# Attention in four double-width units instead of eight, with small VectorE operands in PSUM and extra transposes early on TensorE

## Chip, cores and metric

The kernel runs on the 8 cores of one Trainium2 chip. Every core computes two of the sixteen batch rows, with the same program and no exchange between cores. The metric is the device time of the slowest core, in microseconds. Before the change it is 132.47 us (median of three runs, 131.65 to 132.49).

## What is computed

The reference is one transformer-like layer: cross attention with 32 query heads of width 32 over 8 key/value heads, and a feed-forward with an inhibitory sign on the last fifth of its inputs.

```
x = x + xattn(layernorm(x), ctx, ctx)      # Q = x Wq + bq; K, V = ctx Wk + bk, ctx Wv + bv
    # scores = Q K / sqrt(32) per head, softmax over the 128 keys, y = w V, then y Wo + bo
x = x + scale * ([x_exc, -4 x_inh] @ kernel)   # of layernorm(x) again
```

Shapes: x and ctx are 16 x 128 x 1024, Wq and Wo 1024 x 1024, Wk and Wv 1024 x 256, the feed-forward weight 1024 x 1024.

## The kernel before

The program is written by hand for five engines. Each engine has a list of steps (`LOADS` for the DMA queue of SP, `POOL_STEPS`, `ACT_STEPS`, `DVE_STEPS`, `PE_STEPS`), and a loop runs the list in that order. Nothing reorders the steps; semaphores alone say when a step may start.

A core holds `NB = 2` batch rows of 128 tokens. The stages on TensorE are:

1. Warm-up: `N_WARM` transposes of the identity, before any data is there (L762).
2. Keys and values: `kv_chunk(k)` for eight chunks of 128 input channels (L617 for K, L628 for V), into the four banks of `s_all`. `transpose_x(b, r)` (L641) turns the normalised x of a batch row.
3. Queries: `q_head(m, k0, k1)` for m of 0 to 7 (L653), three fp32r products per chunk of channels, into `bank_a` and `bank_b` in turn. One q_head is 24 matmuls.
4. Attention in units. A unit is `(j, pair, b)`: four key heads (one group of 32 partitions each), two of the four query heads of each, one batch row; there are eight. `scores(n, half)` (L674) makes 4 x 256 score columns in two of the banks of `s_all`, `key_max(n)` (L494, L497) takes maxima of 32 x 32 blocks on VectorE, `turn_max(n)` (L685) transposes them on TensorE, `spread_max(n)` (L504 neg_max, L507 neg_hi, L509 neg_part, L514 mx) makes the negative maximum in two parts on VectorE, `add_max(n)` (L695) adds it to the scores on TensorE, `exps(n)` (L395) is the exponential on ScalarE into `pt`. `attend(n)` (L705 values, L708 sums of ones) follows on TensorE into `bank_y[n % 2]`. Then `inverse(n)` (L521, L524, L526) and `y_norm(n)` (L533) on VectorE, `y_out(n)` (L400) on ScalarE and `y_lo(n)` (L286) on VectorE or GpSimd split the result into two fp32r parts. Units alternate between two halves of `s_all`, two `bank_y`, two `yn` and two `pt`.
5. Output projection: `project(p, k0, k1)` (L724) for eight parts of 512 columns, then `x2_add` (L542) on VectorE.
6. Second layer norm, `transpose_x2` (L739), feed-forward `ffn` (L755), `ffn_out` (L570), store.

fp32 data from HBM (`raw`, seven slots) is split into a high part by ScalarE (`split_hi`, L372) and a low part (`split_lo`, L281) by VectorE or by GpSimd. Chunks 0 and 1 are the two pieces of the first K/V chunk, 2 to 8 the other seven, 9 to 16 are Wq, 17 to 24 Wo. A slot is loaded again only when its low part is made, and q_head(m) waits for the low part of chunk 9 + m. GpSimd also adds `bo` to x (L346), computes the inverse standard deviations (L341) and issues the load of the feed-forward weight (L350).

The unit loop's waits that matter here: `turn_max(n)` needs `block_max`; `add_max(n)` needs `mx`; `exps(n)` needs `add_max(n)`; `scores(n)` needs the exponentials of the unit that last used its half of `s_all`; `project` needs the low part of y of the unit it reads.

Of the kernel before, what the change touches and what calls it, by code (L numbers as in the profile page):

```python
# [60 lines left out]
LOADS = (
    ("raw", 0), ("x", 0), ("raw", 1), ("raw", 2), ("raw", 3), ("raw", 4), ("x", 1), ("raw", 5), ("raw", 6),
    ("raw", 7), ("raw", 8), ("const", 0), ("raw", 9), ("raw", 10), ("raw", 11), ("raw", 12), ("raw", 13),
# [28 lines left out]
    ("v_out", 1), ("split_lo", 11), ("split_lo", 12), ("split_lo", 13), ("make_scale",), ("key_max", 0),
    ("split_lo", 14), ("spread_max", 0), ("key_max", 1), ("spread_max", 1), ("inverse", 0), ("y_norm", 0),
    ("key_max", 2), ("split_lo", 17), ("key_max", 3), ("spread_max", 2), ("split_lo", 20), ("inverse", 1),
    ("y_norm", 1), ("inverse", 2), ("spread_max", 3), ("key_max", 4), ("y_lo", 1), ("y_norm", 2),
    ("split_lo", 23), ("spread_max", 4), ("inverse", 3), ("key_max", 5), ("y_norm", 3), ("x2_add", 0),
# [726 lines left out]
```

## Time and profile before

| | us |
|---|---|
| median of three runs | 132.47 |
| profiled execution, device time | 132.19 |
| its span on the slowest core (7) | 130.4 |
| spans of all cores | 127.3 to 130.4 |
| TensorE matmul busy | 113.6 (87%), 752 instructions |
| TensorE weight loads busy | 84.1 (65%) |
| VectorE busy | 86.4 (66%), 146 instructions |
| ScalarE busy | 45.3 (35%), 62 instructions |
| GpSimd busy | 36.8 (28%), 36 instructions |
| chain that ended last | TensorE 60%, VectorE 23%, DMA 6%, issue 5%, ScalarE 3% |

The span is from the first to the last instruction of a core; the device time has 1.8 us more around it. Busy time of matmuls is an upper figure, since they are pipelined and their ends are modelled: what one costs in a dense run is read better from the distance between the starts of groups, which the chain of work that ended last also shows. PE stands for TensorE, PEld for its weight loads, DVE for VectorE, ACT for ScalarE, POOL for GpSimd.

### The profile page before, as it was taken

How to read it: one execution, taken by the hardware profiler on the slowest of the kernel's cores; microseconds unless marked ns; L12 is line 12 of the kernel's file. 1: busy time of each engine (PE TensorE's matmuls, PEld its weight loads, DVE VectorE, ACT ScalarE, POOL GpSimd, SP SyncE). 2: the span in 40 equal slices, each digit the busy share in tenths (PEclk: the TensorE clock that was granted, in tenths of full speed). 3: DMA queues.
4: the chain of work that ended last, by engine and by line, in shares of the span. 5: the costliest groups of instructions: out<-in, count | busy, mean ns of one | idle time of the engine just before them, and what ended most of it. 6: DMA issues, size and time to landing. Idle time of an engine off the chain costs nothing.

```text
span 130.4 us, 1933 instructions; the slowest of 8 cores (127.3 to 130.4 us)
## 1 busy us (share of the span) xinstructions
PE 113.6 (87%) x752; PEld 84.1 (65%) x752; DVE 86.4 (66%) x146; ACT 45.3 (35%) x62; POOL 36.8 (28%) x36
## 2 busy tenths in 40 slices
PE   5938999999999699839997609999999999899992
PEld 5927997999789376825476206375756888545461
DVE  1267679773479848994199997498796757661422
ACT  3124594735245187703914104031554100303000
POOL 6010651440002509946972980002000001010000
PEclk9995599999999999975699995599999999999999
DMA  4999999999854130792000039400000000002222
GB/s 96 191 288 305 328 289 349 329 314 320 292 167 161 39 124 0 200 216 74 0 0 0 5 116 404 123 0 0 0 0 5 0 0 0 0 3 80 85 81 80
DMA packets 5945, 16.51 MB, mean 127 GB/s; under 512 B 560, under 2 KB 1072, under 8 KB 5936
## 3 DMA queue, kind: packets, MB, share of 16 engines
q1 hardware_dynamic: 4896, 14.29, 35.9%
q0 software_dynamic: 1040, 2.10, 5.3%
q8 instruction: 6, 0.10, 0.3%
q14 instruction: 3, 0.02, 0.1%
HBM read 14.29 MB, written 1.05 MB: 118 GB/s over the span
## 4 chain that ended last, share of the span: by engine, by line
PE 60%; DVE 23%; DMA 6%; issue 5%; ACT 3%; SPq 1%
PE s_all L755 10%; PE bank_a L724 9%; PE bank_b L724 9%; PE bank_a L653 7%; DMA raw<-kvx 6%; PE s_all L674 5%; DVE block_max L494 4%; PE bank_y L705 4%; DVE neg_hi L507 3%; DVE mx L514 3%; PE s_all L617 3%; PE bank_b L653 3%; PE bank_y L708 3%; PE s_all L628 3%; DVE neg_part L509 3%
## 5 line engine op out<-in xcount | busy, mean ns | idle before, releaser
L395 ACT ACTIVATE pt<-s_all 128x1024 f32<-128x1024 f32 x8 | 8.2, 1027 | 26.7 <-PE s_all L695 26.7
L281 POOL TENSOR_TENSOR wq_s<-raw,wq_s 128x1024 fp32r<-128x1024 f32 x3 | 7.7, 2567 | 23.3 <-ACT wq_s L372 23.3
L653 PE MATMUL bank_a<-xt,wq_s 128*128 128x256 f32 x96 | 14.1, 297 | 0.0
L755 PE MATMUL s_all<-ffn_s,xnt 128*128 128x512 f16 (+1 forms) x64 | 13.4, 366 | 0.6 <-DVE xnt L559 0.6
L653 PEld LDWEIGHTS bank_a<-xt,wq_s 128*128 128x128 f32 x96 | 12.6, 199 | 1.7 <-issue 1.5
L724 PE MATMUL bank_a<-wo_s,y_s 128*128 128x512 f32 x48 | 13.5, 430 | 0.0
L653 PE MATMUL bank_b<-xt,wq_s 128*128 128x256 f32 x96 | 13.4, 289 | 0.0
L724 PE MATMUL bank_b<-wo_s,y_s 128*128 128x512 f32 x48 | 12.9, 404 | 0.0
L281 POOL TENSOR_TENSOR wo_s<-raw,wo_s 128x1024 fp32r<-128x1024 f32 x5 | 12.9, 2586 | 0.0
L653 PEld LDWEIGHTS bank_b<-xt,wq_s 128*128 128x128 f32 x96 | 12.1, 191 | 1.2 <-ACT q_s L388 0.7
L494 DVE TRANSPOSE_TENSOR_REDUCE block_max<-s_all 128x32 f32<-128x1024 f32 x8 | 9.9, 1234 | 3.1 <-PE s_all L674 3.0
L695 PE MATMUL s_all<-mx,ones_k 32*128 32x256 f32 x32 | 5.1, 373 | 7.5 <-DVE mx L514 7.5
L724 PEld LDWEIGHTS bank_a<-wo_s,y_s 128*128 128x128 f32 x48 | 9.5, 205 | 2.6 <-DVE x_s L542 0.4
L755 PEld LDWEIGHTS s_all<-ffn_s,xnt 128*128 128x128 f16 x64 | 6.1, 97 | 7.6 <-issue 0.8
L341 POOL TENSOR_TENSOR rstd<-ve,minus_half 128x1 f32<-128x1 f32 x4 | 2.3, 563 | 30.9 <-DVE ve L465 30.9
L674 PE MATMUL s_all<-q_s,kt 32*128 32x256 f32 x64 | 10.6, 452 | 0.0
L724 PEld LDWEIGHTS bank_b<-wo_s,y_s 128*128 128x128 f32 x48 | 8.5, 188 | 2.7 <-issue 0.8
L628 PE MATMUL s_all<-kvx_s 128*128 128x256 f32 x48 | 8.4, 318 | 2.1 <-DVE kvx_s L281 2.1
L372 ACT ACTIVATE wq_s<-raw 128x1024 fp32r<-128x1024 f32 x8 | 8.3, 1055 | 4.7 <-PE bank_b L653 2.4
L281 DVE TENSOR_TENSOR wq_s<-raw,wq_s 128x1024 fp32r<-128x1024 f32 x5 | 6.8, 1354 | 4.6 <-ACT wq_s L372 4.6
L372 ACT ACTIVATE kvx_s<-raw 128x768 fp32r<-128x768 f32 (+2 forms) x9 | 6.6, 770 | 8.3 <-DMA raw<-kvx 8.3
L695 PEld LDWEIGHTS s_all<-mx,ones_k 32*128 32x128 f32 x32 | 3.2, 214 | 9.4 <-DVE mx L514 8.7
(75 smaller groups left out, 180.5 us busy)
## 6 DMA issues: line engine op xcount, KB each, us to landing
raw<-wq SPq DMA_DIRECT2D x8, 512.0 KB, 7.7
raw<-wo SPq DMA_DIRECT2D x8, 512.0 KB, 5.4
raw<-kvx SPq DMA_DIRECT2D x7, 384.0 KB, 10.0
ffn_s<-ffn_w POOLq DMA_DIRECT2D x1, 2048.0 KB, 9.4
x_s<-x SPq DMA_DIRECT2D x2, 512.0 KB, 8.4
out<-x_s SPq DMA_DIRECT2D x3, 256.0 KB, 2.3
bo_s<-bo SPq DMA_DIRECT2D x1, 512.0 KB, 7.4
raw<-kvx SPq DMA_DIRECT2D x1, 256.0 KB, 2.9
```

The source lines that it names most:

```text
L281: engine.tensor_tensor(raw_part(i, LO), raw_whole(i), raw_part(i, HI).bitcast(F32), ALU.subtract).then_inc(done, 1)
L372: act.activation(raw_part(i, HI), raw_whole(i), ACT.Copy).then_inc(raw_hi, 1)
L395: act.activation(pt[n % 2][:, :, :], scores_of(n), ACT.Exp, scale=SOFTMAX_SCALE).then_inc(exp_done, 1)
L494: dve.tensor_reduce(block_max[:, :, HI, :], scores_of(n).rearrange("p u (c s) -> p u c s", s=HD), AX, ALU.max, apply_transpose=True).then_ ...
L507: dve.tensor_copy(neg_hi[:, :], neg_max[:, :]).then_inc(neg_hi_ready, 1)
L628: last = pe.matmul(s_all[:, 2 + b, 0:KV], kvx_s[:, k, c_part, b * P:(b + 1) * P], kvx_s[:, k, w_part, TOK + KV:TOK + 2 * KV], start=k == 0 ...
L653: last = pe.matmul(q_bank[m % 2][:, 0:TOK], wq_s[m % WQN][:, w_part, k, :], xt[:, k, x_part, :], start=k == 0 and (w_part, x_part) == TERM ...
L674: last = pe.matmul(scores_of(n)[:, u, :], kt[rows, j, b * P:(b + 1) * P], q_s[rows, j, 2 * pair:2 * pair + 2, b * P:(b + 1) * P], start=ha ...
L695: last = pe.matmul(scores_of(n)[:, 2 * bank + h, :], ones_k[rows, h, :], mx[rows, :], start=False, stop=True, skip_group_check=True)
L705: pe.matmul(bank_y[n % 2][u * HD:(u + 1) * HD, 0, :], v_s[:, b, head * HD:(head + 1) * HD], pt[n % 2][:, u, :], start=True, stop=True)
L724: last = pe.matmul(q_bank[p % 2][:, :], y_s[:, j, k, y_part, b * P:(b + 1) * P], wo_s[:, j * G + k, w_part, h * HALF:(h + 1) * HALF], star ...
L755: last = pe.matmul(ffn_bank[b][i][:, 0:c1 - c0], xnt[b][:, part, k, :], ffn_s[:, k, c0:c1], start=k == 0 and part == HI, stop=k == KC - 1 ...
```

## The change

Units are `(j, pair)` now and hold both batch rows: four units with 4 x 512 score columns. One unit fills all four banks of `s_all`, one `bank_y` holds its values and one `bank_d` its sums. Scores, maximum, exponentials and attend of a unit are twice as wide; `key_max`, `exps` and `attend` are made in two halves of two key heads each. `neg_max`, `neg_part`, the transposed maxima and the normalised y stay in PSUM (`bank_d`, `bank_y`) instead of SBUF, and the copy of `block_max` is written as a reduction. `attend(n, h)` sends the values of two key heads to one half of the partitions and the sums to the other half. All low parts of chunks 9 to 24 are made by GpSimd, those of 0 to 8 and all of y by VectorE. `x` of a batch row is loaded after the pieces of one more chunk. Twenty-five identity transposes stand between the K/V chunks (14, 5 and 6), and the warm-up has two fewer.

```diff
-UNITS = tuple((j, pair, b) for j in range(J) for pair in range(G // 2) for b in range(NB))
+UNITS = tuple((j, pair) for j in range(J) for pair in range(G // 2))
-UQ = 2 * P
+UQ = NB * 2 * P
-N_WARM = 24
+N_WARM = 22
-    ("raw", 0), ("x", 0), ("raw", 1), ("raw", 2), ("raw", 3), ("raw", 4), ("x", 1), ("raw", 5), ("raw", 6),
+    ("raw", 0), ("raw", 1), ("x", 0), ("raw", 2), ("raw", 3), ("raw", 4), ("raw", 5), ("raw", 6), ("x", 1),
...
+    ("kv_chunk", 0), ("keep_warm", 14), ("kv_chunk", 1), ("transpose_x", 0, 0), ("transpose_x", 0, 1),
+    ("kv_chunk", 2), ("kv_chunk", 3), ("kv_chunk", 4), ("kv_chunk", 5), ("keep_warm", 5), ("kv_chunk", 6),
+    ("transpose_x", 1, 0), ("transpose_x", 1, 1), ("kv_chunk", 7), ("keep_warm", 6), ("q_head", 0, 0, 8),
...
-    bank_y = [nc.alloc_psum_tensor(f"bank_y{i}", [P, 2, UQ], F32) for i in range(2)]
+    bank_y = nc.alloc_psum_tensor("bank_y", [P, UQ], F32)
+    bank_d = nc.alloc_psum_tensor("bank_d", [P, UQ], F32)
+    turned, neg_max, neg_part = bank_d[:, 0:P], bank_d[:, P:P + HD], bank_d[:, P + HD:P + 2 * HD]
...
-            def exps(n):
+            def exps(n, h):
...
-                dve.tensor_copy(block_max[:, :, LO, :], block_max[:, :, HI, :]).then_inc(block_max_ready, 1)
+                    dve.tensor_reduce(block_max[:, :, LO, :], block_max[:, :, HI, :].unsqueeze(3), AX,
+                                      ALU.max).then_inc(block_max_ready, 1)
...
-                dve.tensor_tensor(yn[n % 2][:, :], bank_y[n % 2][:, 0, :], inv[:, :], ALU.mult).then_inc(yn_ready, 1)
+                dve.tensor_tensor(bank_y[:, :], bank_y[:, :], inv[:, :], ALU.mult).then_inc(yn_ready, 1)
...
+            def scores(n):
+                j, pair = UNITS[n]
+                pe.wait_ge(q_ready, j * G + 2 * pair + 2)
+                if n == 0:
+                    pe.wait_ge(k_ready, J)
+                    pe.wait_ge(v_ready, NB)
                 else:
+                    pe.wait_ge(exp_done, 2 * n)
+                for b in range(NB):
+                    for u in range(U4):
+                        rows = slice(u * HD, (u + 1) * HD)
+                        last = pe.matmul(s_all[:, u, b * BQ:(b + 1) * BQ], kt[rows, j, b * P:(b + 1) * P],
...
+            def attend(n, h):
+                j, pair = UNITS[n]
+                pe.wait_ge(exp_done, 2 * n + h + 1)
+                if n:
+                    pe.wait_ge(y_ready, n)
+                for b in range(NB):
+                    cols = slice(b * BQ, (b + 1) * BQ)
+                    for u in (2 * h, 2 * h + 1):
+                        head = j * U4 + u
+                        pe.matmul(bank_y[u * HD:(u + 1) * HD, cols], v_s[:, b, head * HD:(head + 1) * HD],
+                                  pt[n % 2][:, u, cols], start=True, stop=True)
+                    for u in (2 * h, 2 * h + 1):
+                        last = pe.matmul(bank_d[(u ^ 2) * HD:((u ^ 2) + 1) * HD, cols], ones_v[:, :],
+                                         pt[n % 2][:, u, cols], start=True, stop=True)
```

On TensorE, the rows around the attention of the first two units before (query matmuls write `bank_a` and `bank_b`, scores and the added maximum write `s_all`):

```order
L653 MATMUL bank_a<-xt,wq_s_52 128x256 x12
L685 MATMUL bank_y<-ident,block_max 64x128
L705 MATMUL bank_y<-pt_72,v_s 32x256 x4
L708 MATMUL bank_y<-pt_72,ones_v 32x256 x4
L695 MATMUL s_all<-mx,ones_k 128x256 x4
L653 MATMUL bank_a<-xt,wq_s_52 128x256 x6
L674 MATMUL s_all<-q_s,kt 128x256 x2
L653 MATMUL bank_b<-xt,wq_s_53 128x256 x6
L674 MATMUL s_all<-q_s,kt 128x256 x4
L653 MATMUL bank_b<-xt,wq_s_53 128x256 x6
```

On TensorE after the change, from the added maximum of unit 0 to the query matmuls behind its attention (L668 is add_max, L682 and L685 the values and sums, L652 the scores):

```order
L668 MATMUL s_all<-mx,ones_k 128x512 x4
L634 MATMUL bank_a<-xt,wq_s_52 128x256 x18
L682 MATMUL bank_y<-pt_72,v_s 32x256 x2
L685 MATMUL bank_d<-pt_72,ones_v 32x256 x2
L682 MATMUL bank_y<-pt_72,v_s 32x256 x2
L685 MATMUL bank_d<-pt_72,ones_v 32x256 x2
L652 MATMUL s_all<-q_s,kt 128x256 x8
L682 MATMUL bank_y<-pt_72,v_s 32x256 x2
L685 MATMUL bank_d<-pt_72,ones_v 32x256 x2
L682 MATMUL bank_y<-pt_72,v_s 32x256 x2
L685 MATMUL bank_d<-pt_72,ones_v 32x256 x2
L634 MATMUL bank_b<-xt,wq_s_53 128x256 x24
```

The scores of a unit stand in one piece of eight matmuls, where two pieces of two and a shared one of four stood, and values and sums take turns in pairs. Later on TensorE, around unit 2, this stands now (`bank_a<-wo_s,y_s` is the projection):

```order
L685 MATMUL bank_d<-pt_73,ones_v 32x256 x2
L701 MATMUL bank_a<-wo_s,y_s 128x512 x6
L661 MATMUL bank_d<-ident,block_max 128x128
L668 MATMUL s_all<-mx,ones_k 128x512 x4
L652 MATMUL s_all<-q_s,kt 128x256 x8
L682 MATMUL bank_y<-pt_72,v_s 32x256 x2
```

Before, other matmuls stood between every `turn_max` and its `add_max`; here, in unit 2, the added maximum (L668) follows the turned one (L661) directly, and the scores of unit 3 and the attention of unit 2 follow that directly. On GpSimd the rows between the two early inverse standard deviations and the add of `bo`, before:

```order
L341 TENSOR_TENSOR rstd_93<-ve,minus_half 128x1
L281 TENSOR_TENSOR kvx_s<-raw_59,kvx_s 128x768
L341 TENSOR_TENSOR rstd_94<-ve,minus_half 128x1
L281 TENSOR_TENSOR kvx_s<-raw_61,kvx_s 128x768
L281 TENSOR_TENSOR wq_s_52<-raw_58,wq_s_52 128x1024
L281 TENSOR_TENSOR wq_s_51<-raw_56,wq_s_51 128x1024
L281 TENSOR_TENSOR wq_s_52<-raw_57,wq_s_52 128x1024
L281 TENSOR_TENSOR wo_s<-raw_59,wo_s 128x1024
```

And on GpSimd after the change:

```order
L314 TENSOR_TENSOR rstd_91<-ve,minus_half 128x1
L314 TENSOR_TENSOR rstd_92<-ve,minus_half 128x1
L264 TENSOR_TENSOR wq_s_51<-raw_57,wq_s_51 128x1024
L264 TENSOR_TENSOR wq_s_52<-raw_58,wq_s_52 128x1024
L264 TENSOR_TENSOR wq_s_53<-raw_59,wq_s_53 128x1024
L264 TENSOR_TENSOR wq_s_51<-raw_60,wq_s_51 128x1024
L264 TENSOR_TENSOR wq_s_52<-raw_61,wq_s_52 128x1024
L264 TENSOR_TENSOR wq_s_53<-raw_55,wq_s_53 128x1024
L264 TENSOR_TENSOR wq_s_51<-raw_56,wq_s_51 128x1024
L264 TENSOR_TENSOR wq_s_52<-raw_57,wq_s_52 128x1024
L264 TENSOR_TENSOR wo_s<-raw_58,wo_s 128x1024
```

The two K/V pieces are gone from GpSimd, and all eight low parts of Wq stand there one after another, with those of Wo behind them.

## Rows read from the trace of the kernel before

**Rows 1.** Timeline of TensorE, core 7: start us, length us, group [idle before <-releaser].

```profile
26.17 3.04 PE L653 MATMUL bank_a<-xt,wq_s 128*128 128x256 f32 x24
...
57.63 0.80 PE L695 MATMUL s_all<-mx,ones_k 32*128 32x256 f32 x4 [2.57 <-DVE mx L514]
...
78.14 0.80 PE L695 MATMUL s_all<-mx,ones_k 32*128 32x256 f32 x4 [4.35 <-DVE mx L514]
...
100.25 3.01 PE L724 MATMUL bank_a<-wo_s,y_s 128*128 128x512 f32 x12
...
112.69 6.20 PE L755 MATMUL s_all<-ffn_s,xnt 128*128 128x512 f16 x28 [0.37 <-DVE xnt L559]
```

**Rows 2.** Windows, core 7: us, busy PE, PEld, DVE, ACT, POOL, granted clock, DMA, GB/s.

```profile
57.60:64.10 6.50, 6.47 (x42) 3.55 (x46) 2.63 (x5) 3.52 (x6) 4.23 (x3) 0.51 0.27 81
...
77.80:84.30 6.50, 6.16 (x29) 3.40 (x31) 3.88 (x9) 1.44 (x2) 0.00 (x0) 0.50 0.94 290
```

**Rows 3.** Timeline of VectorE, core 7.

```profile
54.45 0.27 DVE L504 TENSOR_REDUCE neg_max<-bank_y 64x32 f32<-64x128 f32 x1
54.76 2.08 DVE L507 CAST neg_hi<-neg_max 64x32 fp32r<-64x32 f32 x1
...
57.16 0.42 DVE L514 TENSOR_TENSOR mx<-neg_part,mask 64x256 fp32r<-64x256 f32 x1
...
61.56 0.42 DVE L533 TENSOR_TENSOR yn<-bank_y,inv 128x256 f32<-128x256 f32 x1
...
74.50 3.58 DVE L514 TENSOR_TENSOR mx<-neg_part,mask 64x256 fp32r<-64x256 f32 x1
```

**Rows 4.** Timeline of GpSimd, core 7.

```profile
51.03 5.77 POOL L281 TENSOR_TENSOR wo_s<-raw,wo_s 128x1024 fp32r<-128x1024 f32 x2
...
60.55 2.36 POOL L281 TENSOR_TENSOR wo_s<-raw,wo_s 128x1024 fp32r<-128x1024 f32 x1
...
75.45 2.35 POOL L281 TENSOR_TENSOR wo_s<-raw,wo_s 128x1024 fp32r<-128x1024 f32 x1
```

**Rows 5.** Chain that ended last, core 7: start us, length us, what.

```profile
26.33 2.88 PE bank_a L653 x24
...
33.53 0.63 PE s_all L674 x4
...
35.07 0.64 PE s_all L674 x8
...
97.30 0.43 PE s_all L695 x4
...
99.32 0.57 PE bank_y L705 x8
99.89 0.43 PE bank_y L708 x8
...
103.26 2.72 PE bank_b L724 x12
```

**Rows 6.** Groups by form: instructions, count, busy us, mean ns, idle before.

```profile
L494 DVE TRANSPOSE_TENSOR_REDUCE block_max<-s_all 128x32 f32<-128x1024 f32 x8 | 9.9, 1234 | 3.1 <-PE s_all L674 3.0
L542 DVE TENSOR_TENSOR x_s<-bank_a,x_s 128x512 f32<-128x512 f32 x4 | 2.8, 692 | 3.1 <-PE bank_a L724 3.1
L286 DVE TENSOR_TENSOR y_s<-yn,y_s 128x256 fp32r<-128x256 f32 x5 | 2.1, 419 | 0.5 <-ACT y_s L400 0.5
```

**Rows 7.** Groups by form, instructions of ScalarE.

```profile
L395 ACT ACTIVATE pt<-s_all 128x1024 f32<-128x1024 f32 x8 | 8.2, 1027 | 26.7 <-PE s_all L695 26.7
L376 ACT ACTIVATE xt<-bank_y 128x512 fp32r<-128x512 f32 x4 | 2.4, 600 | 3.4 <-PE bank_y L641 3.3
```

**Rows 8.** Timeline of TensorE, core 0: its first query matmuls.

```profile
23.92 3.04 PE L653 MATMUL bank_a<-xt,wq_s 128*128 128x256 f32 x24
```

**Rows 9.** Timeline of VectorE, core 7: the normalisation of the second batch row.

```profile
18.30 2.35 DVE L475 TENSOR_SCALAR xn<-x_s,mv,rstd 128x1024 f32<-128x1024 f32 x1
```

**Rows 10.** The warm-up transposes of core 1: ns min/median/max of one, first and last start.

```profile
L762 PE MATMUL bank_b<-ident x24: 272/421/475, 1.5 to 5.6; 128*128 128x128 f32 x24
```

More of the change, by code:

```diff
@@ L92 @@
[L92 to L96, printed above, removed]
@@ new lines @@
+    ("split_lo", 3), ("split_lo", 4), ("xt_out", 0, 0), ("split_lo", 5), ("xt_out", 0, 1), ("split_lo", 6),
+    ("x_stats", 1), ("split_lo", 7), ("x_norm", 1), ("split_lo", 8), ("xt_out", 1, 0), ("xt_out", 1, 1),
+    ("v_out", 0), ("v_out", 1), ("make_scale",), ("key_max", 0, 0), ("key_max", 0, 1), ("spread_max", 0),
+    ("key_max", 1, 0), ("totals", 0), ("key_max", 1, 1), ("inverse", 0), ("spread_max", 1), ("y_norm", 0),
+    ("y_lo", 0), ("key_max", 2, 0), ("key_max", 2, 1), ("totals", 1), ("inverse", 1), ("spread_max", 2),
@@ L104 @@
+    ("y_norm", 1), ("y_lo", 1), ("key_max", 3, 0), ("key_max", 3, 1), ("totals", 2), ("x2_add", 0),
+    ("inverse", 2), ("spread_max", 3), ("y_norm", 2), ("x2_add", 1), ("y_lo", 2), ("x2_add", 2), ("totals", 3),
[3 rows of a table added]
+    ("ffn_out", 0, 0), ("x2t_out", 1, 0), ("x2t_out", 1, 1), ("ffn_out", 0, 1), ("ffn_out", 1, 0),
+    ("ffn_out", 1, 1), ("ffn_out", 1, 2),
 )
 PE_STEPS = (
-    ("kv_chunk", 0), ("kv_chunk", 1), ("transpose_x", 0, 0), ("transpose_x", 0, 1), ("kv_chunk", 2),
-    ("kv_chunk", 3), ("kv_chunk", 4), ("transpose_x", 1, 0), ("transpose_x", 1, 1), ("kv_chunk", 5),
@@ L114 @@
-    ("scores", 3, 1), ("turn_max", 2), ("q_head", 5, 4, 8), ("q_head", 6, 0, 6), ("add_max", 2), ("attend", 1),
-    ("q_head", 6, 6, 8), ("scores", 4, 0), ("attend", 2), ("scores", 4, 1), ("turn_max", 3),
-    ("project", 0, 0, 2), ("q_head", 7, 0, 4), ("add_max", 3), ("q_head", 7, 4, 6), ("turn_max", 4),
-    ("q_head", 7, 6, 8), ("scores", 5, 0), ("attend", 3), ("scores", 5, 1), ("add_max", 4),
-    ("project", 0, 2, 4), ("attend", 4), ("turn_max", 5), ("scores", 6, 0), ("project", 1, 0, 1),
@@ new lines @@
+    ("kv_chunk", 2), ("kv_chunk", 3), ("kv_chunk", 4), ("kv_chunk", 5), ("keep_warm", 5), ("kv_chunk", 6),
+    ("transpose_x", 1, 0), ("transpose_x", 1, 1), ("kv_chunk", 7), ("keep_warm", 6), ("q_head", 0, 0, 8),
+    ("q_head", 1, 0, 8), ("q_head", 2, 0, 2), ("scores", 0), ("q_head", 2, 2, 8), ("q_head", 3, 0, 4),
+    ("turn_max", 0), ("q_head", 3, 4, 8), ("q_head", 4, 0, 2), ("add_max", 0), ("q_head", 4, 2, 8),
+    ("attend", 0, 0), ("scores", 1), ("attend", 0, 1), ("q_head", 5, 0, 8), ("q_head", 6, 0, 2),
@@ new lines @@
+    ("turn_max", 1), ("q_head", 6, 2, 8), ("add_max", 1), ("q_head", 7, 0, 6), ("scores", 2),
+    ("q_head", 7, 6, 8), ("attend", 1, 0), ("attend", 1, 1), ("project", 0, 0, 2), ("turn_max", 2),
+    ("add_max", 2), ("scores", 3), ("attend", 2, 0), ("attend", 2, 1), ("project", 0, 2, 4),
+    ("project", 1, 0, 1), ("turn_max", 3), ("project", 1, 1, 4), ("project", 2, 0, 2), ("add_max", 3),
+    ("project", 2, 2, 4), ("project", 3, 0, 1), ("attend", 3, 0), ("attend", 3, 1), ("project", 3, 1, 4),
@@ L758, in ffn, with keep_warm @@
                         last.then_inc(ffn_done, 1)
+            def keep_warm(count):
+                for _ in range(count):
+                    pe.transpose(bank_b[:, 0:P], ident[:, :], ident[:, :])
             pe.wait_ge(const_made, 2)
-            for _ in range(N_WARM):
-                pe.transpose(bank_b[:, 0:P], ident[:, :], ident[:, :])
+            keep_warm(N_WARM)
             for step, *i in PE_STEPS:
```

228 lines of the change are left out of this document (87 added, 141 removed), and 6 rows, old and new, of the table DVE_STEPS.

## Prediction

> **What bounds the kernel now.** I read the spans of the cores first, then TensorE's timeline on the slowest core (7), then its waits, then VectorE and GpSimd beside them. TensorE is the engine to follow: three stages lie one behind the other on it. Up to 26.2 us it makes keys and values; from there to 100.25 us, 74.1 us, queries, attention and the first four projections; from 100.25 us to the span's end at 130.4 us, 30.15 us, the rest [rows 1]. The change works mainly on the middle stage.
>
> What the 74.1 us consist of, at the prices of dense stretches [rows 5]: 8 q_heads at 2.88 = 23.0; four projections at 2.85, between the 3.01 of [rows 1] and the 2.72 of the chain, = 11.4; scores of a unit as two pieces of 0.63, or, in the first four units, where two units' pieces touch, 0.63 + 0.64 + 0.63 for a pair, 8.8 in all; added maxima 8 x 0.43 = 3.4; values and sums 8 x (0.57 + 0.43) = 8.0; eight turned maxima, about 1.0. That is 55.6. The prices without a place are those of [rows 5]. Waits of TensorE take 9.5, of which the two longest, 2.57 and 4.35, are for `mx` [rows 1]. Behind each of those the granted clock stands at half, 1.2 instead of 2.4 GHz, for about 6.5 us [rows 2], and half of such a stretch is lost: 2 x 3.25 = 6.5. The last 2.5 are small gaps between groups.
>
> Why `mx` is late: the cast to `neg_hi` took 2.08 us, ending at 56.84, and GpSimd's two low parts ended at 56.80; `mx` took 3.58, ending at 78.08, and GpSimd's last low part ended at 77.80; free of GpSimd `mx` took 0.42 [rows 3, 4]. These VectorE operations read and write SBUF. Under the same GpSimd passes `neg_max` (PSUM to SBUF) took 0.27 and `y_norm` (one operand in PSUM) 0.42, not held [rows 3, 4].
>
> **The change part by part.**
>
> *Work of TensorE in the middle stage.* Query and projection work stays. Scores of a double unit are 8 matmuls in one piece, on four row groups for each batch row. Before, a piece with all four row groups took 0.64, as long as one with two [rows 5]. I take 2 x 0.64 = 1.28 for a unit; if the two batch rows overlap it is about 0.9. Four units: 5.1 instead of 8.8. The added maximum is 4 matmuls of twice the columns, now on four row groups instead of two: 0.43 to 0.5, four times, 1.9 instead of 3.4 (upper bound 0.86 each). Values and sums: each group of four takes two partition groups of each kind, so again all four at once: 8 x 1.0 = 8.0 as before; if values and sums do not overlap, 16.0. Turned maxima 0.4. Sum: 23.0 + 11.4 + 5.1 + 1.9 + 8.0 + 0.4 = 49.8, and the list walked through below comes to 50.0, so 5.6 less.
>
> *The chain of a unit.* Both halves of `s_all` are one unit now, so scores(n+1) waits for both exponentials of n. After the scores: two block maxima of 1.23 [rows 6] and a small reduction, together 2.75; turned, 0.15; then three small operations near 0.27 [rows 3] and `mx` with 512 columns at 0.69 [rows 6], 1.45; added maximum 0.45; two exponentials at 1.03 [rows 7]. Totals and the broadcast transpose are priced like the 512-wide row, 0.69 each, the two reciprocals as small, together 1.85; y_norm 0.69, y_out 0.60 [rows 7], y_lo 0.69.
>
> I walk TensorE's list from the first q_head (0): scores 0 end at 7.8, `add_max(0)` at 14.15 without a wait (2.2 us of query work cover the 1.45); scores 1 end 18.6; `add_max(1)` 25.95, no wait; scores 2 29.4; attend 1 32.1; half of project 0 to 33.5; turned 33.65. Here the cover is gone: nothing stands between turn_max(2) and add_max(2), and VectorE has just finished `inverse(1)` (33.95), so `mx` is ready at 35.4: 1.8 us idle. Then scores 3 wait for both exponentials, until 38.0: 2.1 us idle. attend 2 to 41.3, add_max(3) at 47.6 under projection work, attend 3 to 51.75, project 3 to 53.9. Project 4 reads unit 3's y in its second half: totals, inverse, the x2_add placed ahead, y_norm, y_out and y_lo end at 56.6, when TensorE has been ready since 55.3: 1.3 idle. So 53.9 + 1.3 = 55.2 instead of 74.1.
>
> To this come half of the small gaps (fewer groups), 1.2, and the clock. The two waits in unit 2 lie 0.45 us apart and make 3.9 us together; before, 4.35 us brought the clock down [rows 1, 2]. I count one stretch at half clock, 3.25. Middle stage: 55.2 + 1.2 + 3.25 = 59.7.
>
> *GpSimd.* All 16 low parts of 1024 columns at 2.36 [rows 4], with two adds of `bo`: about 43 us without pause, from some 2.4 us before the first q_head. A q_head needs one each and lasts 2.88, so it holds; the last (Wo) part is made near 45, project 4 needs it at 53.9. The load of the feed-forward weight goes out near 32. Nothing of this is on the path while 2.36 stays below 2.88. VectorE loses 8 passes of 1.2 and keeps time for the double operations.
>
> *Small operations in PSUM.* `neg_hi`, `neg_part`, `mx` and `y_lo` now have one operand in PSUM, the reduction that replaces the copy has one in SBUF. Nearest rows: `y_norm`, not held under GpSimd [rows 3, 4]. I take no stall; upper bound a GpSimd pass of 2.36 for each.
> Does an operand in PSUM cost more by itself? `y_lo` with both operands in SBUF took 419 ns, `y_norm` of the same width with one in PSUM 0.42 [rows 3, 6]: no surcharge. The Trainium skill ("VectorE: DVE Perf Modes", the section on the TRN2 errata) charges a Vector operation from PSUM 62 cycles more than one from SBUF, which speaks against this change: by it an estimate of 65 ns each, some 1 us over four units. The rows decide; the sum has none of it.
>
> *Keys and values.* Core 0 started its queries at 23.92, core 7 at 26.17 [rows 1, 8]; these are the bounds of what the stage gives today. The new order brings the second piece of chunk 0 sooner and x of the second batch row later, behind three more chunks. Its normalisation was held to 2.35 by a GpSimd pass [rows 9]; now GpSimd is free then, unless its first low part of Wq gets ahead of VectorE's last K/V part, 2.4 us. The first q_head also waits for that low part, 2.36 instead of VectorE's 1.2. Two gains and two losses of 1 to 2 us each: I take 26.0, range 24 to 28.
>
> The idle transposes lie where TensorE waits for data; 14 of them last 1.5 to 3 us, the last 11 about 1.2. They can keep the clock up: on core 1 the warm-up transposes went from 475 to 272 ns each with only transposes before them [rows 10]. The Trainium skill ("TensorE: Matmul & The Clock Gate", Part 4 on the transpose) says that the full clock does not engage for transposes. By that rule the 14 would buy nothing and the first q_head would be at its late end; the trace differs.
>
> *The rest.* The x2 steps move by a place or two; what they can save is the 0.37 wait ahead of the feed-forward [rows 1]: 30.15 - 0.35 = 29.8.
>
> **Sum.** 26.0 + 59.7 + 29.8 = 115.5 us span, and 1.8 around it as in the profiled execution (132.19 against 130.4): 117.3 us. The median of the runs before, 132.47, is 0.3 above that execution, so no correction.
>
> **Rivals.**
> 1. *VectorE is still held by GpSimd* (slower). If a PSUM operand is no protection, `neg_hi`, `neg_part` and `mx` of units 0 to 2, nine operations, each wait for a pass, as GpSimd is now never idle there: 9 x 2.36 = 21.2, less 0.7 of cover in units 0 and 1 each, 20: 137. From 6 held passes on it is slower than before. Against it: `neg_max` and `y_norm` in [rows 3]. If only the cast is held, three passes: about 123.
> 2. *Values and sums do not overlap*: +8, 125. For it: in no row of before do they alternate. Against it: four groups on different partitions run at once.
> 3. *The clock falls twice*, or the transposes do nothing: +3.25 in the middle or +2 early, 119 to 122.
> 4. *No fall at all*, and the batch rows' scores overlap: -3.25 and -1.5, 112.5.
>
> **How the numbers follow.** Forecast 0.50 (its own range 114 to 120); rival 4 0.15; rival 3 0.15; rival 2 0.08; cast alone or a few passes held 0.06; rival 1 in full, or a GpSimd that takes over 2.88 per part and starves every q_head, 0.06. Range 111.5 to 125. About 1% is what a measurement can tell here. Only rival 1 in full reaches 131: faster 0.92, same 0.02, slower 0.06.
>
> **What would show it.** Right: first q_head at 24 to 28; `neg_hi` and `neg_part` near 0.2 to 0.3 and `mx` near 0.7 under GpSimd passes; score pieces of 0.9 to 1.3; waits for `mx` and for the exponentials in unit 2 only; one stretch at half clock there; project 4 some 58 to 60 us behind the first q_head. Wrong: a VectorE operation of over 2 us whose end is a GpSimd end; sums at twice their distance; q_heads waiting for GpSimd's low parts; a wait ahead of every add_max.

## The result, and the profile after

The changed kernel takes 118.44 us (median of four runs, 117.53 to 118.69), against 132.06 us (131.25 to 132.49) for the kernel before in the same comparison: a ratio of 0.896, with the 95% interval 0.889 to 0.903. The forecast was 117.3. The profiled execution took 118.36 us, with a span of 116.6 us on core 1, the slowest (112.3 to 116.6 over the cores). Here and below, medians take in all executions, ratios leave out those in which one die ran slower at a lower granted clock, so the two can differ by a microsecond.

From the page of the kernel after: its granted clock in 40 slices and the shares of the chain that ended last:

```profile
PEclk9999558999999999999999855999999999999999
PE 62%; DVE 12%; DMA 11%; ACT 5%; issue 3%; POOL 3%; SPq 1%; ACTq 0%
```

And the granted clock from the page of the kernel before:

```profile
PEclk9995599999999999975699995599999999999999
```

VectorE's share of the chain fell from 23% to 12%. On the slowest core the granted clock now falls twice, once early and once in the middle. Before, it fell three times: once early as well, and twice in the attention [rows 2]. So one fall is gone, and the early one is not new.

Timeline of TensorE, core 1, in the columns of [rows 1] (L740 are the added transposes, L598 and L609 the K and V chunks, L634 the queries, L652 the scores, L668 the added maximum, L701 the projections):

```profile
6.84 1.69 PE L740 MATMUL bank_b<-ident 128*128 128x128 f32 x14
12.12 1.65 PE L598 MATMUL s_all<-kvx_s 128*128 128x256 f32 x6 [3.58 <-DVE kvx_s L264]
...
28.70 3.11 PE L634 MATMUL bank_a<-xt,wq_s 128*128 128x256 f32 x24
...
35.34 1.15 PE L652 MATMUL s_all<-q_s,kt 32*128 32x256 f32 x16
36.41 2.42 PE L634 MATMUL bank_a<-xt,wq_s 128*128 128x256 f32 x18
...
61.69 1.65 PE L701 MATMUL bank_a<-wo_s,y_s 128*128 128x512 f32 x6
...
65.36 0.51 PE L668 MATMUL s_all<-mx,ones_k 32*128 32x512 f32 x4 [1.91 <-DVE mx L488]
67.99 2.09 PE L652 MATMUL s_all<-q_s,kt 32*128 32x256 f32 x16 [2.13 <-ACT pt L366]
...
73.20 1.65 PE L701 MATMUL bank_a<-wo_s,y_s 128*128 128x512 f32 x6
...
85.77 1.52 PE L701 MATMUL bank_a<-wo_s,y_s 128*128 128x512 f32 x6
88.68 1.66 PE L701 MATMUL bank_a<-wo_s,y_s 128*128 128x512 f32 x6 [1.39 <-DVE y_s L512]
```

Queries start at 28.70 instead of 26.17 us on the slowest core. From there to project 4, with the wait inside it counted, are 85.77 - 28.70 + 1.39 = 58.46 us, where 74.1 stood. TensorE waits 1.91 and 2.13 us in unit 2, and 1.39 us in project 4 for unit 3's y.

Windows of the same core, in the columns of [rows 2]: most of the early stage, the stretch in it behind the 14 transposes, and the one from the scores of unit 3 on.

```profile
8.00:27.00 19.00, 14.84 (x101) 14.36 (x100) 15.09 (x20) 9.11 (x13) 4.45 (x3) 0.82 0.99 318
12.00:17.00 5.00, 4.88 (x23) 4.88 (x24) 3.11 (x5) 2.75 (x4) 0.00 (x0) 0.50 1.02 331
...
68.00:72.50 4.50, 4.50 (x40) 2.45 (x44) 3.05 (x3) 0.82 (x2) 4.50 (x3) 0.50 0.90 267
```

For comparison, the early stage of the kernel before on its slowest core, 7:

```profile
8.00:27.00 19.00, 16.95 (x113) 16.25 (x114) 14.89 (x23) 11.89 (x17) 7.22 (x5) 0.82 0.99 317
```

VectorE in the changed kernel, the counterpart of [rows 3], one operation of unit 1 and the four of unit 2:

```profile
52.66 0.19 DVE L481 CAST neg_hi<-bank_d 128x32 fp32r<-128x32 f32 x1
...
63.79 0.27 DVE L478 TENSOR_REDUCE bank_d<-bank_d 128x32 f32<-128x128 f32 x1
64.09 0.19 DVE L481 CAST neg_hi<-bank_d 128x32 fp32r<-128x32 f32 x1
64.32 0.26 DVE L483 SCALAR_TENSOR_TENSOR bank_d<-neg_hi,low_row,bank_d 128x32 f32<-128x32 f32 x1
64.61 0.69 DVE L488 TENSOR_TENSOR mx<-bank_d,mask 128x512 fp32r<-128x512 f32 x1
```

GpSimd beside it, the counterpart of [rows 4]:

```profile
48.87 7.12 POOL L264 TENSOR_TENSOR wo_s<-raw,wo_s 128x1024 fp32r<-128x1024 f32 x3
...
64.50 2.36 POOL L264 TENSOR_TENSOR wo_s<-raw,wo_s 128x1024 fp32r<-128x1024 f32 x1
```

The cast of unit 1 took 0.19 us in the middle of three GpSimd passes. In unit 2 the reduction of the turned maximum, the cast, the low part and `mx` take 1.4 us together, `mx` under a GpSimd pass. Before, one cast alone had taken 2.08 and one `mx` 3.58.

### The profile page after: what moved, and what is told of

Its sections match the earlier page's. It is cut to its first block, busy times and chain, and to the rows that moved or that the text cites. A ratio compares the mean times of both kernels' runs of the same rounds, so it can differ in the third digit from the quotient of the medians.

```text
span 116.6 us, 1878 instructions; the slowest of 8 cores (112.3 to 116.6 us)
## 1 busy us (share of the span) xinstructions
PE 102.4 (88%) x755; PEld 81.1 (70%) x755; DVE 63.1 (54%) x107; ACT 43.6 (37%) x58; POOL 48.0 (41%) x35
## 4 chain that ended last, share of the span: by engine, by line
PE 62%; DVE 12%; DMA 11%; ACT 5%; issue 3%; POOL 3%; SPq 1%; ACTq 0%
PE s_all L732 11%; PE bank_b L701 10%; PE bank_b L634 8%; PE bank_a L634 8%; PE bank_a L701 8%; DMA raw<-kvx 7%; DVE kvx_s L264 5%; DMA raw<-wo 4%; PE s_all L652 4%; PE bank_y L682 3%; PE bank_d L685 3%; PE s_all L598 2%; POOL wq_s L264 2%; PE s_all L609 2%; ACT kvx_s L343 1%
## 5 line engine op out<-in xcount | busy, mean ns | idle before, releaser
L264 POOL TENSOR_TENSOR wq_s<-raw,wq_s 128x1024 fp32r<-128x1024 f32 x8 | 19.4, 2434 | 6.9 <-ACT wq_s L343 6.9
L264 POOL TENSOR_TENSOR wo_s<-raw,wo_s 128x1024 fp32r<-128x1024 f32 x8 | 18.9, 2386 | 0.0
L701 PE MATMUL bank_a<-wo_s,y_s 128*128 128x512 f32 x48 | 12.5, 400 | 1.4 <-DVE y_s L512 1.4
L634 PE MATMUL bank_b<-xt,wq_s 128*128 128x256 f32 x96 | 12.7, 287 | 0.6 <-ACT q_s L359 0.6
L634 PEld LDWEIGHTS bank_b<-xt,wq_s 128*128 128x128 f32 x96 | 11.9, 191 | 1.7 <-ACT q_s L359 0.9
L634 PE MATMUL bank_a<-xt,wq_s 128*128 128x256 f32 x96 | 12.8, 286 | 0.0
L598 PE MATMUL s_all<-kvx_s 128*128 128x256 f32 x48 | 8.8, 327 | 4.2 <-DVE kvx_s L264 4.2
L634 PEld LDWEIGHTS bank_a<-xt,wq_s 128*128 128x128 f32 x96 | 11.9, 191 | 0.6 <-issue 0.6
L701 PE MATMUL bank_b<-wo_s,y_s 128*128 128x512 f32 x48 | 12.3, 397 | 0.0
L701 PEld LDWEIGHTS bank_a<-wo_s,y_s 128*128 128x128 f32 x48 | 8.7, 188 | 4.5 <-DVE y_s L512 1.8
L264 DVE TENSOR_TENSOR kvx_s<-raw,kvx_s 128x768 fp32r<-128x768 f32 (+2 forms) x9 | 9.9, 1109 | 3.3 <-ACT kvx_s L343 3.3
L598 PEld LDWEIGHTS s_all<-kvx_s 128*128 128x128 f32 x48 | 7.4, 225 | 4.6 <-DVE kvx_s L264 4.6
L701 PEld LDWEIGHTS bank_b<-wo_s,y_s 128*128 128x128 f32 x48 | 8.8, 188 | 2.2 <-issue 0.4
L682 PE MATMUL bank_y<-pt,v_s 128*32 128x256 f32 x64 | 9.2, 433 | 0.0
L685 PE MATMUL bank_d<-pt,ones_v 128*32 128x256 f32 x64 | 9.2, 433 | 0.0
```

What stands on the lines that cost most here:

```text
L264: engine.tensor_tensor(raw_part(i, LO), raw_whole(i), raw_part(i, HI).bitcast(F32), ALU.subtract).then_inc(done, 1)
L598: last = pe.matmul(s_all[:, j, 0:TOK], kvx_s[:, k, w_part, TOK + j * P:TOK + (j + 1) * P], kvx_s[:, k, c_part, 0:TOK], start=k == 0 and (w ...
L634: last = pe.matmul(q_bank[m % 2][:, 0:TOK], wq_s[m % WQN][:, w_part, k, :], xt[:, k, x_part, :], start=k == 0 and (w_part, x_part) == TERM ...
L682: pe.matmul(bank_y[u * HD:(u + 1) * HD, cols], v_s[:, b, head * HD:(head + 1) * HD], pt[n % 2][:, u, cols], start=True, stop=True)
L685: last = pe.matmul(bank_d[(u ^ 2) * HD:((u ^ 2) + 1) * HD, cols], ones_v[:, :], pt[n % 2][:, u, cols], start=True, stop=True)
L701: last = pe.matmul(q_bank[p % 2][:, :], y_s[:, j, k, y_part, b * P:(b + 1) * P], wo_s[:, j * G + k, w_part, h * HALF:(h + 1) * HALF], star ...
```

## The experiments

Four theories were tested. A: the time comes from taking the small operations of VectorE out of SBUF, since GpSimd then no longer holds them. B: it comes from the double width. D: the early stage is late because VectorE's last K/V part is held behind GpSimd's first part of Wq. E, formed on the way, about one copy of 11.41 us: it waits for the end of GpSimd's whole row of passes, not for one. The times of the kernel before, beside which the ratios stand, were 131.97 us in the comparison with the first four kernels, 131.12 with the next four and 131.69 with the last four; all intervals are 95%.

### Width or operands

**The kernel before, eight narrow units, with `neg_max` and `neg_part` in PSUM and the copy as a reduction.**

```diff
-    neg_max = buf("neg_max", [MR, HD], F32)
-    neg_part = buf("neg_part", [MR, HD], F32)
...
-                dve.tensor_copy(block_max[:, :, LO, :], block_max[:, :, HI, :]).then_inc(block_max_ready, 1)
+                dve.tensor_reduce(block_max[:, :, LO, :], block_max[:, :, HI, :].unsqueeze(3), AX,
+                                  ALU.max).then_inc(block_max_ready, 1)
...
+                neg_max = bank_y[n % 2][0:MR, 1, P:P + HD]
+                neg_part = bank_y[n % 2][0:MR, 1, P + HD:P + 2 * HD]
```

> The kernel before with one edit: neg_max and neg_part lie in PSUM and the copy of block_max is a reduction; eight units, order and transposes as before. Theory A (the waits for mx and the half clock behind them came from VectorE being held by GpSimd passes, and a PSUM operand frees it): the 2.57 and 4.35 us waits shrink to under 1 us, at least one of the two stretches at half clock goes (3.25 each), neg_hi and mx stay near 0.2 and 0.4 us under GpSimd passes; time 119 to 124 us. Theory B (the double units are what brings the gain): 128 us or more.

Measured: 118.20 us, ratio 0.899 (0.894 to 0.903). These few lines bring 13.8 us in the old structure, as much as the whole change, and slightly more than the range expected. TensorE on the slowest core, 7: its first queries, the added maxima of units 2 and 4, which had waited 2.57 and 4.35 us in [rows 1], and project 4.

```profile
25.55 3.04 PE L654 MATMUL bank_a<-xt,wq_s 128*128 128x256 f32 x24
...
53.01 0.50 PE L696 MATMUL s_all<-mx,ones_k 32*128 32x256 f32 x4
...
66.53 0.50 PE L696 MATMUL s_all<-mx,ones_k 32*128 32x256 f32 x4 [0.80 <-DVE mx L515]
...
85.82 2.56 PE L725 MATMUL bank_a<-wo_s,y_s 128*128 128x512 f32 x10
```

The middle stage is 85.82 - 25.55 = 60.3 us instead of 74.1. Its clock stays full (PEclk shows one dip, ahead of the queries). VectorE of the same core shows both kinds of operation side by side, while GpSimd's passes run from 56.98 to 64.24 without a pause:

```profile
58.49 0.18 DVE L508 CAST neg_hi<-bank_y 64x32 fp32r<-64x32 f32 x1
...
60.60 0.18 DVE L495 TENSOR_REDUCE block_max<-block_max 128x32 f32<-128x32 f32 x1
60.70 1.31 DVE L284 TENSOR_TENSOR y_s<-yn,y_s 128x256 fp32r<-128x256 f32 x1
...
62.26 3.05 DVE L279 TENSOR_TENSOR wo_s<-raw,wo_s 128x1024 fp32r<-128x1024 f32 x1
```

In these rows what reads or writes PSUM, and the reduction from SBUF to SBUF, is not held; what has two inputs in SBUF is (`y_s` 1.31 for 0.42, `wo_s` 3.05 for 1.2). Theory A holds; B falls as the main cause.

**The changed kernel, double units, with `neg_max` and `neg_part` in SBUF and the copy as before.**

```diff
-    turned, neg_max, neg_part = bank_d[:, 0:P], bank_d[:, P:P + HD], bank_d[:, P + HD:P + 2 * HD]
+    turned, neg_max, neg_part = bank_d[:, 0:P], neg_max_s[:, :], neg_part_s[:, :]
...
-                    dve.tensor_reduce(block_max[:, :, LO, :], block_max[:, :, HI, :].unsqueeze(3), AX,
-                                      ALU.max).then_inc(block_max_ready, 1)
+                    dve.tensor_copy(block_max[:, :, LO, :], block_max[:, :, HI, :]).then_inc(block_max_ready, 1)
```

> The changed kernel with neg_max and neg_part back in SBUF and block_max copied again; double units and transposes stay. Theory A (held by GpSimd): block_max copy, neg_hi, neg_part and mx of units 0 to 2 wait for whole GpSimd passes of 2.4 us, several of them on the path: 8 to 20 us slower than the changed kernel, 126 to 138 us. Theory B (double units bring the gain): under 3 us slower, 121 us or less.

Measured: 132.74 us, ratio 1.012 (1.005 to 1.018). Without the PSUM operands and the reduction the double units give nothing. VectorE, core 2, in units 1 and 2:

```profile
49.33 0.88 DVE L473 COPY block_max<-block_max 128x64 f32<-128x64 f32 x1
...
51.72 0.85 DVE L482 CAST neg_hi<-neg_max_s 128x32 fp32r<-128x32 f32 x1
52.61 2.29 DVE L484 SCALAR_TENSOR_TENSOR neg_part_s<-neg_hi,low_row,neg_max_s 128x32 f32<-128x32 f32 x1
...
63.55 11.41 DVE L473 COPY block_max<-block_max 128x64 f32<-128x64 f32 x1
```

GpSimd, core 2:

```profile
47.75 7.10 POOL L266 TENSOR_TENSOR wo_s<-raw,wo_s 128x1024 fp32r<-128x1024 f32 x3
...
63.35 2.39 POOL L266 TENSOR_TENSOR wo_s<-raw,wo_s 128x1024 fp32r<-128x1024 f32 x1
65.69 2.34 POOL L321 TENSOR_TENSOR x_s<-x_s,bo_s 128x1024 f32<-128x1024 f32 x1
67.99 6.92 POOL L266 TENSOR_TENSOR wo_s<-raw,wo_s 128x1024 fp32r<-128x1024 f32 x3
```

In unit 2 a copy of 64 elements per partition lasts 11.41 us, to 74.96, and GpSimd's fifth pass in a row ends at 74.91. TensorE waited 10.31 us in one piece. On seven cores this copy took 11.4 to 12.2 us. On core 6 it took 1.00, and a later operation of the chain, the cast, 10.38, again to the end of GpSimd's row. Unit 1 looks different: GpSimd made three passes in a row there too, to 50.16, 52.53 and 54.85, and the copy, the cast and `neg_part` ended at 50.21, 52.57 and 54.90, each with a pass of its own.

**That kernel with a pause in GpSimd's row**: its second add of `bo` waits for `mx` of unit 2.

```diff
+                if b == 1:
+                    pool.wait_ge(mx_ready, 3)
```

> The double units with the small operations in SBUF (run e2_wide_sbuf, 132.7 us, one copy of 11.41 us in unit 2), and one more wait: GpSimd starts its second add of bo only when mx of unit 2 is made. Theory E (an SBUF-to-SBUF operation of VectorE that starts under GpSimd waits until GpSimd's whole row of back-to-back instructions ends, not for one pass): the copy gets in after one pass, under 3 us, and the time falls by 7 to 10 us, to 123 to 126 us. Rival (it waits for a fixed time or has another cause): 131 us or more.

Measured: 123.29 us, ratio 0.936 (0.930 to 0.942), 9.4 us less, though GpSimd does the same work later. The copy on VectorE, core 1:

```profile
64.23 2.24 DVE L475 COPY block_max<-block_max 128x64 f32<-128x64 f32 x1
```

GpSimd, core 1:

```profile
64.01 2.39 POOL L266 TENSOR_TENSOR wo_s<-raw,wo_s 128x1024 fp32r<-128x1024 f32 x1
69.88 2.35 POOL L323 TENSOR_TENSOR x_s<-x_s,bo_s 128x1024 f32<-128x1024 f32 x1 [3.47 <-DVE mx L491]
```

The copy now ends with the one pass, 66.47 against 66.40, and GpSimd pauses there. So the length of this copy was set by the row behind it, as theory E says. As a rule for every held operation E does not hold: unit 1 above shows three that waited for one pass each inside a row.

**The changed kernel with the copy alone put back** (the second hunk above).

> The changed kernel with one edit: the second half of block_max is written by a copy again instead of a reduction; neg_max and neg_part stay in PSUM. If a copy between SBUF places must wait until GpSimd pauses (in the run with all small operations in SBUF one such copy took 11.41 us, over four GpSimd instructions in a row): in unit 2 it takes 8 to 12 us again, 125 to 131 us. If a copy waits for one pass of 2.4 us only and the long one was a sum of other effects: 118.5 to 122 us.

Measured: 118.84 us, ratio 0.908 (0.896 to 0.920). Without it the changed kernel took 118.44, at 0.896 (0.889 to 0.903). So the copy costs 0.4 us by the medians and 1.5 by the ratios, whose intervals overlap. The 125 us or more of the long wait did not come; the time lies in the range of the other reading, one pass at most. The copies of unit 3 on cores 0 and 3, one row of each:

```profile
72.57 1.67 DVE L471 COPY block_max<-block_max 128x64 f32<-128x64 f32 x1
...
67.46 4.38 DVE L471 COPY block_max<-block_max 128x64 f32<-128x64 f32 x1
```

They are held to the end of GpSimd's row (74.19 and 71.78), on core 3 over two passes, but project work stands behind them on TensorE. Unit 2's copies took 0.20 us on core 0, at 61.49, while GpSimd issued a load (61.51 to 62.56), and 0.43 to 2.42 on the others, where each ended with the pass that it had begun under. On cores 2, 3 and 4 GpSimd's next pass followed that one at once. What a held operation costs depends on where in GpSimd's row it lands and on what covers it.

**The two edits of the first experiment apart, in the kernel before**: PSUM for `neg_max` and `neg_part`, with the copy kept; and the copy as a reduction, with both tiles in SBUF.

> The kernel before with neg_max and neg_part in PSUM; block_max is still copied within SBUF. Theory: the two long waits of before, for mx at 57.6 and 78.1 us, were neg_hi, neg_part and mx held by GpSimd; with them gone most of the gain of the run e1_narrow_psum (13.8 us) is there: 119 to 122 us. Rival (the copy, held for 2.41 and 1.11 us in before, is the larger part): 126 us or more.

> The kernel before with the copy of block_max written as a reduction; neg_max and neg_part stay in SBUF. By the theory the copy's share is small, 130 to 132.5 us; if copies were the larger part: under 126 us. If both edits alone give little and only together much, the held operation only moves from one to the next.

Measured: 125.70 us (0.954, 0.949 to 0.960) and 129.85 us (0.985, 0.979 to 0.991). Against 131.69 that is 6.0 and 1.8 us, 7.8 in sum, where both together gave 13.8. The first missed its expectation of 119 to 122 us: the copy's share is larger than thought. The second came out just under its 130 to 132.5. With PSUM alone, VectorE, core 3:

```profile
71.38 2.33 DVE L495 COPY block_max<-block_max 128x32 f32<-128x32 f32 x1
```

With the reduction alone, VectorE, core 2:

```profile
69.86 2.29 DVE L510 SCALAR_TENSOR_TENSOR neg_part<-neg_hi,low_row,neg_max 64x32 f32<-64x32 f32 x1
72.18 3.58 DVE L515 TENSOR_TENSOR mx<-neg_part,mask 64x256 fp32r<-64x256 f32 x1
```

The hold moves to another operation of the chain that can be held: to the copy in the one, where the copies at 63.34 and 71.38 took 2.22 and 2.33 us that had taken 0.18 before, and past the cast to `neg_part` and `mx` in the other, where TensorE waits 4.35 us again.

### The early stage

**The changed kernel without its 25 transposes.**

```diff
-    ("kv_chunk", 0), ("keep_warm", 14), ("kv_chunk", 1), ("transpose_x", 0, 0), ("transpose_x", 0, 1),
+    ("kv_chunk", 0), ("kv_chunk", 1), ("transpose_x", 0, 0), ("transpose_x", 0, 1),
```

(and the same for the 5 and the 6)

> The changed kernel without its 25 transposes between the K/V chunks (warm-up of 22 stays). If the transposes hold the clock: more cores have half clock between 9 and 18 us and the slowest core starts its first q_head later, 1 to 2 us slower. If they do nothing for it: same time within 1 us, or up to 0.7 us faster by the last eleven that stand in TensorE's path.

Measured: 117.44 us, ratio 0.894 (0.886 to 0.901); first queries at 25.6 to 27.8 us, with the transposes 24.6 to 28.7. The mean clock from 8 to 27 us was below full on seven of eight cores without them and on five with them. They seem to keep the clock up on a few cores, but the time shows nothing of it. The two runs differ in one more thing: without the transposes GpSimd's first part of Wq held VectorE on seven cores (the second normalisation at 2.85 us instead of 0.81 on five, the last K/V part at 3.1 on two), with them on three. So this comparison does not isolate the clock.

**VectorE makes the low part of chunk 9**, the first of Wq, so that GpSimd stays idle while VectorE makes the last K/V part.

```diff
-    ("inv_std", 0), ("inv_std", 1), ("split_lo", 9), ("split_lo", 10), ("split_lo", 11), ("split_lo", 12),
+    ("inv_std", 0), ("inv_std", 1), ("split_lo", 10), ("split_lo", 11), ("split_lo", 12),
...
-    ("x_stats", 1), ("split_lo", 7), ("x_norm", 1), ("split_lo", 8), ("xt_out", 1, 0), ("xt_out", 1, 1),
+    ("x_stats", 1), ("split_lo", 7), ("x_norm", 1), ("split_lo", 8), ("xt_out", 1, 0), ("xt_out", 1, 1), ("split_lo", 9),
```

> The changed kernel, with the low part of the first Wq chunk (9) made by VectorE behind its own last K/V part instead of by GpSimd. Theory D (on the cores that start their queries late, VectorE's last K/V part is held for 3.1 us by GpSimd's first Wq part): that part takes 0.95 us, the first q_head of the slowest core starts 1 to 2 us earlier, 116.5 to 117.5 us. Rival (the late start is the cold clock and the later loads): same within 0.7 us.

Measured: 116.36 us, ratio 0.890 (0.878 to 0.901), 2.1 us less by the medians and 0.9 by the ratios, whose intervals overlap. The last K/V part in the changed kernel, VectorE, core 1:

```profile
23.40 3.15 DVE L264 TENSOR_TENSOR kvx_s<-raw,kvx_s 128x768 fp32r<-128x768 f32 x1
```

GpSimd beside it:

```profile
21.43 1.20 POOL L314 TENSOR_TENSOR rstd<-ve,minus_half 128x1 f32<-128x1 f32 x1 [10.29 <-DVE ve L434]
23.02 2.70 POOL L264 TENSOR_TENSOR wq_s<-raw,wq_s 128x1024 fp32r<-128x1024 f32 x1 [0.39 <-ACT wq_s L343]
```

And in this experiment, VectorE, core 0:

```profile
21.90 0.96 DVE L264 TENSOR_TENSOR kvx_s<-raw,kvx_s 128x768 fp32r<-128x768 f32 x1
```

3.15 became 0.96. The first queries, at 25.3 to 27.1 us, now wait 0.72 us for VectorE's part of Wq. In the changed kernel the collision had happened on cores 1, 3 and 4, its three slowest; in this run neither the last K/V part nor the second normalisation was held on any core. Theory D holds for the part and for the start of the queries; what it is worth in time is within the noise.

**The early stage of the kernel before in the changed kernel**: its order of loads and parts, no transposes between chunks, 24 at the start.

```diff
-    ("raw", 0), ("raw", 1), ("x", 0), ("raw", 2), ("raw", 3), ("raw", 4), ("raw", 5), ("raw", 6), ("x", 1),
+    ("raw", 0), ("x", 0), ("raw", 1), ("raw", 2), ("raw", 3), ("raw", 4), ("x", 1), ("raw", 5), ("raw", 6),
...
-    ("inv_std", 0), ("inv_std", 1), ("split_lo", 9), ("split_lo", 10), ("split_lo", 11), ("split_lo", 12),
+    ("inv_std", 0), ("split_lo", 4), ("inv_std", 1), ("split_lo", 6), ("split_lo", 10), ("split_lo", 11), ("split_lo", 12),
```

> The changed kernel with the early stage of the kernel before, up to the first q_head: its load order, its warm-up of 24, no transposes between chunks, its order of steps, GpSimd making chunks 4, 6 and 10 and VectorE 5, 7, 8, 9. Theory D again, now for the whole early stage: it starts its queries at 23 to 26 us instead of 24.6 to 28.7, and the time is 115 to 117 us. Rival (the early stage of the change is as good, the spread is chance): 118 to 119 us.

Measured: 114.74 us, ratio 0.878 (0.868 to 0.888); first queries at 23.4 to 25.8 us. So the new early stage costs 118.44 - 114.74 = 3.7 us by the medians, 2.4 by the ratios (0.896 - 0.878, of 132). With an early stage like that of the first experiment, this kernel also says what width, the projections' order and GpSimd's low parts are worth on top of free operands: ratio 0.878 against 0.899, 2.3%, about 3 us. The intervals nearly touch, so that figure is rough.

### The clock in unit 2

**Transposes in the two waits of unit 2**, 14 ahead of the added maximum and 16 ahead of the scores of unit 3.

```diff
-    ("add_max", 2), ("scores", 3), ("attend", 2, 0), ("attend", 2, 1), ("project", 0, 2, 4),
+    ("fill_gap", 14), ("add_max", 2), ("fill_gap", 16), ("scores", 3), ("attend", 2, 0), ("attend", 2, 1), ("project", 0, 2, 4),
```

> The changed kernel with 14 idle transposes between turn_max(2) and add_max(2) and 16 between add_max(2) and scores(3), in time that TensorE waits anyway (1.9 and 2.1 us). Theory C (the fall of the clock in unit 2 follows from TensorE standing still, and transposes count as work): clock stays full there, scores(3) and attend(2) run at 0.6 of their length, 3 us faster, 115.5 us. Rival (transposes do not count, or the fall has another cause): same time.

Measured: 115.13 us, ratio 0.875 (0.868 to 0.881), 3.3 us less. TensorE, core 5, the slowest:

```profile
60.82 1.65 PE L701 MATMUL bank_a<-wo_s,y_s 128*128 128x512 f32 x6
...
62.42 1.69 PE L740 MATMUL bank_b<-ident 128*128 128x128 f32 x14
64.49 0.51 PE L668 MATMUL s_all<-mx,ones_k 32*128 32x512 f32 x4 [0.38 <-DVE mx L488]
64.93 1.96 PE L740 MATMUL bank_b<-ident 128*128 128x128 f32 x16
67.13 1.15 PE L652 MATMUL s_all<-q_s,kt 32*128 32x256 f32 x16 [0.24 <-ACT pt L366]
...
70.21 1.65 PE L701 MATMUL bank_a<-wo_s,y_s 128*128 128x512 f32 x6
```

The window over both waits and the work behind them, core 5:

```profile
62.40:71.60 9.20, 8.51 (x90) 6.47 (x89) 6.45 (x11) 3.41 (x4) 9.18 (x5) 1.00 0.79 230
```

Counted from the projection ahead of them, the waits end when they ended before, but the granted clock stays at 2.4 GHz, scores of unit 3 take 1.15 instead of 2.09 us, and from one projection to the next are 9.39 us instead of 11.51, 2.1 less. The remaining 1 us of the medians' difference lies ahead of it: the slowest first queries were at 27.9 there and 28.7 in the changed kernel.

### A version that beats both

The early stage of before and the filled waits (16 and 18 transposes), first alone, then with the x2 addition of part 3 placed behind `y_norm(3)` on VectorE, since project 4 waits for that y.

```diff
-    ("inverse", 3), ("x2_add", 3), ("y_norm", 3), ("y_lo", 3), ("x2_add", 4), ("x2_stats", 0, 0),
+    ("inverse", 3), ("y_norm", 3), ("x2_add", 3), ("y_lo", 3), ("x2_add", 4), ("x2_stats", 0, 0),
```

> The kernel with the early stage of before, and 16 and 18 idle transposes in the two waits of unit 2. If both effects add: 3 us below the one without the transposes, 112 to 114 us, faster than both kernels. If the clock falls elsewhere instead: 115 us or more.

> The kernel of the run e8_early_fill with one step of VectorE moved: x2_add(3) stands behind y_norm(3) instead of in front of it, since y_out(3) and y_lo(3) are what project(4) waits 1.39 us for. If that wait is the chain totals, inverse, x2_add, y_norm, y_out, y_lo: it falls to 0.5 to 0.9 us and the time by 0.5 to 1 us, 112 to 112.5 us. Rival (x2_add only changes place and its own waiter stalls): same.

Measured: 112.88 us (ratio 0.862, 0.854 to 0.870) and 111.73 us (0.848, 0.844 to 0.853). The wait inside project 4 fell from 1.39 to 0.62 us, on every core.

## Why the prediction was right and where it was not

**The direction and what protects VectorE: shown.** The prediction took operands in PSUM as not held, on `neg_max` and `y_norm` in [rows 3]. Every cast took 0.19 and every `mx` 0.69 us on all cores, and putting the operands and the copy back cost 14.3 us (132.74 against 118.44). Rival 1 did not come. With the operands in SBUF its bill of one pass for each operation fits unit 1 and not unit 2, where one copy waited for five passes. The rival's "from 6 held passes on it is slower than before" is a slip: 117.3 + 6 x 2.36 = 131.5 is still under 132.5, so it takes seven. The reduction in the place of the copy was priced as not held too, and it was not (0.22 us each); but the prediction had not seen that the copy was part of the trouble, which the experiment with PSUM alone shows (on core 3 three copies held 2.2 to 2.4 us each). How the 14.3 us divide between the copy and the PSUM operands in the double units was not measured.

**Middle stage: 59.7 forecast, 58.5 measured.** Waits of 1.8, 2.1 and 1.3 were forecast, 1.91, 2.13 and 1.39 came. Two terms were mis-sized. The scores of a unit take 36.41 - 35.34 = 1.07 instead of 1.28 us, nearly the 0.9 of rival 4: the two batch rows overlap in part. The fall of the clock costs 2.25 us (68.00 to 72.50 at half) instead of 3.25. Values and sums do overlap, against rival 2: from 45.23 to 46.24 a half unit takes 1.0. One fall of the clock there was right, and the experiment with filled waits shows that the two waits bring it down. A wait that the walk did not have, 0.62 us for ScalarE's `q_s` at 55.49, came on the slowest core alone. GpSimd did not work "without pause": between its parts of Wq it waited for ScalarE's high parts, up to 2.01 us at a time, and its last part of Wo ended 47.4 us behind the first query instead of 45; behind its first query TensorE never waited for one of these parts on this core.

**Early stage: the step that failed.** The prediction took 26.0, range 24 to 28; the slowest core began its queries at 28.70. "Two gains and two losses of 1 to 2 us each" did not cancel. The loss that it named and did not take, GpSimd's first low part of Wq ahead of VectorE's last K/V part, came on the three slowest cores, at 3.15 instead of 0.95 us, and undoing it is worth 1 to 2 us, which the intervals do not set apart from nothing. The gain that it took, that the 14 transposes "can keep the clock up", did not come in the time: they end 3.58 us before the next chunk starts, and the chunks behind that wait ran at half clock from 12 to 17 us. From 8 to 27 us the mean granted clock was 0.82 on the slowest core of both kernels, so the later start is not a colder clock than before. Without the transposes the time is 1 us lower, which lies within the intervals. With the whole early stage of before it is 2.4 to 3.7 us lower; beyond the held part, its loads and steps were not tried one by one.

**The rest: 29.8 forecast, 116.6 - 87.16 = 29.4 measured**, 87.16 being project 4's start with its wait.

**The sum** misses by 1.1 us: 2.7 too low early, 1.2 too high in the middle, 0.4 too high in the rest, and 0.1 more between profiled execution and median. Errors of opposite sign hide the failed step, so that the total came this close is in part luck.

**What the sum attributed.** The prediction's sum credited 5.6 us to the work of double units and the rest of the middle stage's gain to waits and clock. As an account of that kernel it is nearly right, but as a statement of cause it would mislead: the same gain comes without any double unit. Where units wait less anyway, double ones save matmul time and lose the cover between `turn_max(2)` and `add_max(2)`.
